# Keys and values of the last cross attention prepared inside and right behind the third layer's experts

**Profiler page.** How to read it: one execution, slowest core, us unless ns; L and a number is a source line. 1 busy time by engine, 2 the same in 40 slices (tenths; PEclk the granted TensorE clock), 3 DMA queues, 4 the chain that set the end, 5 groups by cost and what they waited for, 6 DMA issues and landing times.

```text
span 1216.5 us, 17418 instructions
## 1 busy us (share of the span) xinstructions
PE 883.6 (73%) x5755; PEld 689.4 (57%) x5755; DVE 674.6 (55%) x1521; ACT 505.1 (42%) x1068; POOL 531.2 (44%) x632
## 2 busy tenths in 40 slices
PE   4896599986997699999864999047771166378885
PEld 2674499754665466666543998036650055257763
DVE  2674524487675556666616443567757812356642
ACT  2574055564444154454330554034552022345542
POOL 3352244485464234444421543685535147534420
PEclk8898599988999799999975999558895579679997
DMA  5000254110000000000004222100004222300001
GB/s 211 2 14 22 89 187 107 50 42 22 1 1 25 0 1 5 5 5 6 9 10 162 61 65 49 30 26 10 1 1 150 63 65 38 78 1 2 1 1 35
DMA packets 42662, 50.30 MB, mean 41 GB/s; under 512 B 8000, under 2 KB 35776, under 8 KB 42192
## 3 DMA queue, kind: packets, MB, share of 16 engines
q1 hardware_dynamic: 35152, 37.59, 9.3%
q0 software_dynamic: 7424, 11.61, 4.5%
HBM read 36.43 MB, written 12.75 MB: 40 GB/s over the span
## 4 chain that ended last, share of the span: by engine, by line
PE 50%; DVE 23%; issue 10%; POOL 6%; ACT 6%; DMA 4%; POOLq 0%; DVEq 0%; SPq 0%; ACTq 0%
PE ps L1168 6%; PE ps L1181 6%; PE ps L638 3%; PE ps L1965 3%; PE ps L1976 3%; PE ps L680 2%; PE ps L1979 2%; DVE nmax L2187 2%; PE ps L626 2%; PE ps L1993 2%; PE ps L682 2%; PE ps L2009 2%; PE ps L703 2%; DVE queries_r L2155 1%; DVE nmax L765 1%
## 5 line engine op out<-in xcount | busy, mean ns | idle before, releaser
L1206 ACT ACTIVATE big<-ps,big 128x128 f32<-128x128 f32 x320 | 91.2, 368 | 114.8 <-PE ps L1168 114.8
L1122 POOL DMA_INDIRECT kblk<-rows,idx x80 | 82.3, 1028 | 128.5 <-PE ps L1152 70.0
L2220 POOL TENSOR_TENSOR keys_r<-big,cw 128x1024 fp32r<-128x1024 f32 x32 | 63.7, 1996 | 104.2 <-PE ps L1979 90.8
L2187 DVE TENSOR_REDUCE nmax<-ps 128x2 f32<-128x512 f32 x128 | 82.1, 683 | 43.4 <-PE ps L1965 42.4
L1168 PE MATMUL ps<-kblk,big 128*128 128x128 f32 x640 | 90.4, 286 | 4.0 <-issue 1.9
L349 POOL TENSOR_SCALAR rstd<-mv 128x2 f32<-128x2 f32 x48 | 11.3, 236 | 187.7 <-DVE mv L344 187.0
L1181 PE MATMUL ps<-big 128*128 128x128 f32 (+1 forms) x640 | 86.8, 279 | 0.8 <-DVE kblk L1251 0.4
L1168 PEld LDWEIGHTS ps<-kblk,big 128*128 128x128 f32 x640 | 81.0, 198 | 8.2 <-issue 6.2
L2110 ACT ACTIVATE big<-ps 128x1024 f32<-128x1024 f32 x64 | 64.6, 1023 | 47.8 <-PE ps L1979 47.8
L1181 PEld LDWEIGHTS ps<-big 128*128 128x128 f32 x640 | 78.8, 194 | 1.3 <-issue 0.6
L638 PE MATMUL ps<-xnT,big 128*128 128x256 f32 x192 | 61.1, 447 | 15.4 <-ACT big L720 8.6
(11 more groups left out here) (332 smaller groups left out, 2289.7 us busy)
## 6 DMA issues: line engine op xcount, KB each, us to landing
big<-in_experts SPq DMA_DIRECT2D x24, 578.0 KB, 5.9
results<-kblk SPq DMA_DIRECT2D x80, 64.0 KB
cw<-in_cols SPq DMA_DIRECT2D x1, 2143.0 KB, 14.3
big<-in_xw SPq DMA_DIRECT2D x3, 704.0 KB, 4.1
pT<-in_wide_w SPq DMA_DIRECT2D x1, 2048.0 KB, 9.2
kblk<-rows,idx POOLq DMA_INDIRECT x80, 2.6
x<-in_x SPq DMA_DIRECT2D x1, 1024.0 KB, 7.8
choice_sums_odd<-xn SPq DMA_DIRECT2D x1, 1024.0 KB, 15.7
```

The source lines that it names most:

```text
L1122: g.indirect_dma_start(tok_x[:, b % 4, :], None, self.rows, bass.IndirectOffsetOnAxis(ap=idx[:, b:b + 1], axis=0), bounds_check=N - 1, oob ...
L1206: ins = a.activation(tok_h[:, b % 2, c, :], ps[:, 2 + b % 2, 128 * c:128 * c + 128], self.gelu, bias=self.slot(b).bias1[:, c:c + 1])
L2187: v.tensor_reduce(nmax[:, n % 2, k, 2 * g:2 * g + 2], ps[:, k, :].rearrange("p (h k) -> p h k", h=2), X_AXIS, ALU.max, negate=True).then_i ...
```

**Starting point.**

- time, median of 3 runs: 1220.19 us (1218.03 to 1222.47)
- the profiled execution's own time: 1218.27 us
- its span: 1216.5 us
- granted TensorE clock, mean: 0.852
- PE busy: 883.6 us (73%)
- DVE busy: 674.6 us (55%)
- ACT busy: 505.1 us (42%)
- POOL busy: 531.2 us (44%)

**Task.**

```python
    def _L2_ffn_ref(x, gate_w, ln_w, ln_b, fc1s, b1s, fc2s, b2s):
        ...
        vals, idx = jax.lax.top_k(scores.T, k)        # k = 256 tokens for each of 8 experts
        ...
        h = jnp.einsum('knd,nfd->knf', y, fc1s) + b1s
        h = jax.nn.gelu(h, approximate=True)
        out = jnp.einsum('knf,ndf->knd', h, fc2s) + b2s
        out = out * kept_w[..., None]
        xf = xf.at[flat_idx].add(out.reshape(k * n, d))

    def _L3_xattn_ref(values, keys, query, fm_w, fm_b, fc_w, fc_b):
        def _feature_map(x, fm_w, fm_b):
            z = jnp.einsum('nshd,ed->nshe', x, fm_w) + fm_b
            return jnp.concatenate([jnp.exp(z), jnp.exp(-z)], axis=-1)
        ...
        v, k, q = (_feature_map(x, fm_w, fm_b) for x in (v, k, q))
        scores = jnp.einsum('nqhd,nkhd->nhqk', q, k) / jnp.sqrt(jnp.float32(EMBED))
        attn = jax.nn.softmax(scores, axis=-1)
        out = jnp.einsum('nhql,nlhd->nqhd', attn, v)
        out = out.reshape(N, S, HEADS * EXP_DIM)
        return out @ fc_w.T + fc_b
    ...
    x = x + _L2_ffn_ref(_layernorm(x, axis=-1), ...)
    x = x + _L3_xattn_ref(ctx_1024, ctx_1024, _layernorm(x, axis=-1), ...)
```

**Change tried.** GpSimd's zeroing of `v_all` for layer 3 is left out; VectorE zeroes its halves beside experts 2 and 6. The product for the raw keys waits for the last GELU in place of the last bias sum. The first part of the raw keys goes to `xnT`, the second to `q_raw`, and ScalarE's second part waits for the last bias sum in place of the first split. The first two of eight loads of the sums are cut in two, with a semaphore of their own for the second pair.

```diff
@@ class XAttn
-            def __init__(self, layer, order, pre, ln, pe_after=(), sync_after=None, pool_after=(), ahead=None):
+            def __init__(self, layer, order, pre, ln, pe_after=(), sync_after=None, pool_after=(), ahead=None, keys_after=(), act_after=()):
                 self.pe_after, self.pool_after, self.ahead = pe_after, pool_after, ahead
+                self.keys_after, self.act_after = keys_after or pe_after, act_after
...
+            def k_raw_at(self, part):
+                return q_raw if part == self.parts - 1 else xnT[:, :]
+
+            def dve_zero(self, v, e):
+
+                if e == 2:
+                    v.memset(self.v_all[:, 4:8, :, :], 0.0)
+                if e == 6:
+                    v.memset(self.v_all[:, 0:4, :, :], 0.0).then_inc(self.s.v_zeroing, 1)
...
             def pe_prepare(self, p):
                 s = self.s
+                p.wait_ge(s.w_in, 16 * self.q0 + 16)
+                for sm, value in self.keys_after:
+                    p.wait_ge(sm, value)
+                for t_ in range(4):
+                    p.matmul(ps[:, 2 + t_, :], self.wk[:, t_, :], K("ctxT2")[:, :, 0, :], start=True, stop=True).then_inc(s.k_raw, 1)
                 for sm, value in self.pe_after:
                     p.wait_ge(sm, value)
-                p.wait_ge(s.w_in, 16 * self.q0 + 16)
-                for t_ in range(4):
-                    p.matmul(ps[:, 2 + t_, :], self.wk[:, t_, :], K("ctxT2")[:, :, 0, :], start=True, stop=True).then_inc(s.k_raw, 1)
@@ act_prepare
                     if part > 0:
-                        a.wait_ge(s.k_split, self.q0 + part)
+                        for sm, value in self.act_after:
+                            a.wait_ge(sm, value)
                     for t_ in range(4):
                         a.wait_ge(s.k_raw, 4 * self.q0 + t_ + 1)
-                        dst = q_raw[:, 512 * t_:512 * t_ + 512]
+                        dst = self.k_raw_at(part)[:, 512 * t_:512 * t_ + 512]
@@ dve_prepare_keys
                     v.wait_ge(s.k_done, self.q0 + part + 1)
-                    linked(v, v.tensor_scalar(q_upper.bitcast(I32), q_raw.bitcast(I32), -4096, K("split_sign")[:, 1:2].bitcast(I32),
+                    raw_k = self.k_raw_at(part)
+                    linked(v, v.tensor_scalar(q_upper.bitcast(I32), raw_k.bitcast(I32), -4096, K("split_sign")[:, 1:2].bitcast(I32),
                                               ALU.bitwise_and, ALU.bitwise_xor))
-                    v.scalar_tensor_tensor(k_split[:, part, :, :].rearrange("p t n -> p (t n)"), q_raw, K("split_all")[:, 1:2], q_upper,
+                    v.scalar_tensor_tensor(k_split[:, part, :, :].rearrange("p t n -> p (t n)"), raw_k, K("split_all")[:, 1:2], q_upper,
@@ Choice.sync_rest
-                for k in range(4):
-                    sp.dma_start(x[:, 4 * k:4 * k + 4, :], sums[:, 4 * k:4 * k + 4, :]).then_inc(s.back[k], 16)
-                    sp.dma_start(xn[:, 4 * k:4 * k + 4, :], sums1[:, 4 * k:4 * k + 4, :]).then_inc(s.back[k], 16)
+                for at, n, landed in ((0, 2, s.back[0]), (2, 2, in_x), (4, 4, s.back[1]), (8, 4, s.back[2]), (12, 4, s.back[3])):
+                    sp.dma_start(x[:, at:at + n, :], sums[:, at:at + n, :]).then_inc(landed, 16)
+                    sp.dma_start(xn[:, at:at + n, :], sums1[:, at:at + n, :]).then_inc(landed, 16)
@@ Choice.dve
-            def dve(self, v):
+            def dve(self, v, beside):
...
                     if e + 1 < E:
                         self.dve_rows(v, e + 1)
+                    beside(v, e)
                     v.wait_ge(self.r.fc2_done, self.n0 + e + 1)
@@ build
-        pre3 = PreNorm(2, landed=[(c2.s.back[b // 2], 32) for b in range(B)], more=xn)
+        pre3 = PreNorm(2, landed=[(c2.s.back[0], 32), (in_x, 48)] + [(c2.s.back[b // 2], 32) for b in range(2, B)], more=xn)
         a3 = XAttn(3, 2, pre3, Norm(x, 1e-5, shifted=True), [(c2.s.biased, E)], sync_after=[(m2.s.logits, 6)],
-                   pool_after=[(c2.s.idx_done, 1)])
+                   keys_after=[(row_signals.gelu_done, sum(BLOCKS) + FC * E)], act_after=[(c2.s.biased, E)])
@@ vector
-            c2.dve(v)
+            c2.dve(v, a3.dve_zero)
@@ gpsimd
             c2.pool(g)
-            a3.pool_prepare(g)
             a3.pool(g)
```

**After the run.** New time over old: 0.9929, so faster.

| | before | after |
|---|---|---|
| time, median of 14 runs each | 1221.3 us (1215.48 to 1228.14) | 1213.61 us (1207.46 to 1217.8) |
| ratio | | 0.9929, 95% interval 0.9905 to 0.9953 |
| the profiled execution: time, span | 1218.27, 1216.5 us | 1213.17, 1211.4 us |
| granted clock, mean | 0.852 | 0.856 |
| DVE busy, POOL busy | 674.6, 531.2 us | 679.7, 529.4 us |

What follows compares the result with a forecast made beforehand. The prediction took the chain from the third layer's experts to the last cross attention to run through VectorE. First sum near 1045.3 against 1054.22 removes 8.9 us: 1220.2 - 8.9 = 1211.3; stated as 1211.4 us, between 1207.3 and 1215.5.

Steps and rivals of the forecast that it cites:

- nothing is gated by GpSimd: Ahead of the key splits: VectorE no longer waits for GpSimd's zeroes, which held it until 1043.68.
- VectorE's branch: Key splits before the last cross attention: raw keys at 1037.6, first split done 1041.3, second near 1045.0.
- The step that failed: the loads: Loads of x before the first sum: halved first loads, issued at 1041.91, land by about 1044.5 to 1045.5.
- the way to no gain: GpSimd's scatters: zeroings and first split hold them up 5.4 us, low clock lengthens some 3 us: 1219.7; same 0.06.
- The step that was missing: the clock: TensorE's wait for the first normalized block: some 9 us for 18 probably still loses the clock; if kept, 3 to 5 us lower.
- shift as a whole: Everything behind the first sum hangs on it and moves earlier with it, by 8.9 us.

**Why the prediction was right, and where two of its steps failed.**

The prediction was 1211.4 us, faster, from 8.9 us less (its sum gives 1211.3). Measured were 1213.61 us against 1221.3 in the same series, a ratio of 0.9929, or 8.7 us less (5.7 to 11.6). Direction and size hold; in the traces, however, the size is made up of one step that was too large and one that was missing. Below, a scatter is the indirect DMA by which GpSimd adds 128 rows of an expert to one of the sums in DRAM; the first sum is VectorE's addition of the first tiles that SyncE loads back from them; and places are counted from the layer's first scatter, since executions of one kernel reach it up to 4.9 us apart.

**The main cause.** GpSimd's zeroing of the values' buffer, 4.10 us behind its last scatter, kept VectorE from the key splits until 1043.68 in the trace before; the splits then ended last ahead of the first sum. With this zeroing alone moved to VectorE's waits inside the experts, the first sum started 6.1 us earlier (51.88 from the first scatter against 57.96) and the kernel took 1213.93 us against 1223.26, a ratio of 0.9933 (0.9900 to 0.9967). With the zeroing alone put back on GpSimd, and the rest of the change kept, the first sum was only 2.6 us earlier than before the change and the time 1221.07 us against 1223.26, no difference that can be told. This was foreseen as "nothing is gated by GpSimd".

**VectorE's branch.** The prediction had VectorE through both splits near 1045.0, in place of 1054.04. It was: 48.65 us behind the first scatter, which is 1044.9 in the time of the trace before, 9.1 us less. Two small errors cancel in it: the first raw keys were there 0.8 us earlier than before, not 0.4, and the first mask step (the integer step with which a split begins) took 1.57 us, not 1.28. The zeroing on VectorE took 1.76 us a half, where the prediction had 2.05, in its waits for the experts' products; a scatter beside it took 1.56 us as ever, and the seventh expert's first scatter stood at 36.75 as before (36.77). In two of seven profiles with the zeroing moved a gather near the first half landed late and cost 1.6 to 1.8 us ahead of the third expert's scatters; the three profiles with the zeroing on GpSimd don't have it, and no run shows whether the zeroing has to do with it.

**The step that failed: the loads.** The prediction kept the first load's issue at 1041.91 and let it land by 1045.5. The landing was sized rightly (2.7 us from the first issue to the first sum's data, where 2.6 to 3.6 were allowed), but the load was issued 2.5 us later (48.15 from the first scatter against 45.65), and the first sum waited 2.30 us for it; so 7.0 us were gained there and not 8.9. The cause is that VectorE's splits now run beside GpSimd's last two scatters, which took 2.18 and 3.44 us in place of 1.55. With the splits held back until the last scatter had landed, both took 1.55 us again and the load was issued at 45.65. The prediction named this contention, but only as the way to no gain, and gave it no term in the sum. There it had 5.4 us: 4.1 for the two zeroings, which cost nothing, and 1.28 for one split step, where the splits cost 2.5. Loads of full size cost another 0.7 to 0.9 us at the first sum. The second raw buffer is mostly hidden by the late load: VectorE is through the splits at 48.65 with the whole change and at 51.70 with the zeroing moved alone, but the first sums are only 0.9 us apart.

**The step that was missing: the clock.** The prediction had everything behind the first sum shift as a whole. In both profiles of before it takes 162.3 us from the first sum to the end, in both of after 159.7 and 159.9. From the granted clock in windows of 5 us (a window at 0.84 has 1.6 us at half, if the rest is at full), TensorE stands at half clock (1.2 GHz) for about 28.4 us behind the first sum before, in both profiles, and for 25.1 and 25.8 us after. The other kernels fit: about 19.5 us at half and 158.2 us to the end with loads of full size and with the zeroing moved alone, 20.8 and 158.6 with a wait that opened too early to keep the splits from the scatters, 21.1 and 159.0 with the mask step of the splits given a second tensor as input, 25.9 and 160.3 with the zeroing on GpSimd. So in the profiles of eight kernels a longer low stretch goes with a longer rest. That it is the cause is argued from this, as no run changes the clock alone. That the shorter wait of TensorE (11.57 us in place of 18.04) is what shortened it is not borne out: with the splits held back until the last scatter had landed TensorE waited 14.52 us and had one of the shortest low stretches, 19.9 us and 158.42 to the end. The timed runs can't settle it either. That same kernel's profile is 8.2 us under before from the first scatter to the end, its timed runs are 2.0 us under (5.4 less to 1.5 more), which the first sum's shift of 4.4 us accounts for alone. How much of the 2.6 us is in the median of the change stays open.

**Right by offsetting.** Ahead of the first sum 1.9 us less than forecast, behind it 2.6 us more in the profiles. That the two errors nearly cancel is luck. The absolute value is 2.2 us over the forecast: 1.1 us because the later series has the kernel before at 1221.3, not 1220.19, and 1.1 because the medians are 7.7 us apart and not 8.8.

The Trainium skill, "SBUF — State Buffer", section "Who interferes with whom", says that VectorE and GpSimd share a port pair as an exclusive lock, for which a VectorE instruction contends in a two-port mode, or, against a GpSimd instruction that reads SBUF, with two inputs from SBUF. The trace doesn't name modes; that the mask step runs in a two-port mode is argued from its 1.28 us against 2.29 with a second tensor as input. This case's traces agree where a scatter begins under such a step: it ended 1.42 us behind the mask step that was running (2.22 us) and 1.43 us behind the two-input step (2.38 us). The section also says that a VectorE instruction with at most one input from SBUF, outside such a mode, doesn't contend. The traces agree for the zeroing, which has no input (1.76 us beside a scatter of 1.56). They don't agree with the page's "the other **fully blocks**" for a mask step that begins inside a scatter: it took 1.57 us in place of 1.28, so it waited 0.29 us, and still ran to its end ahead of the scatter, which took 2.18.

**What to carry to other kernels.**

Before work is moved forward onto an idle engine, look at what else runs in its new place: here 9.1 us on VectorE's branch became 7.0 us at the join, because the splits, now earlier, held up the engine that feeds the other branch. Of a change in several parts, find the one on the chain first: one moved memset had 6.1 of the 7.0 us, and three further edits shared the rest. And compare stretches from a common event, with a second profile of before, where two executions of one kernel differ by half of the effect or more (996.26 and 1001.15 for the same instruction of the same kernel).

**What the runs showed of the hardware.**

- GpSimd's scatter (an indirect DMA of 128 rows, 1.55 us) is held up by some steps of VectorE. Begun under a mask step or under a two-input step, it ended 1.42 and 1.43 us behind that step's end. A mask step (one tensor input, 1.28 us alone for 2048 columns) that began 0.5 us into a scatter stretched it from 1.55 to 2.18 us, in each of the four profiles that have this order; a two-input step that began 0.5 us into one left it at 1.55 us, in one profile.
- With a two-input step running at its start (until 1045.69) and a mask step next (to 1047.02), a scatter took 3.44 us and ended at 1047.14. That is 1.45 us behind the two-input step, as above without a mask step next, and 0.12 us behind the mask step; so the runs don't show that the mask step added anything.
- A slower instruction can be the quicker choice on the chain: with the mask at 2.29 us in place of 1.28 to 1.57, the scatters lost 0.8 us in place of 2.5, and the first sum came 0.45 us earlier in the one profile. What it does to the whole time isn't shown.
- A semaphore increment of its own that stands behind GpSimd's scatters in the program doesn't say that they are done: it released VectorE at 1043.32, ahead of scatters that ran from 1044.70 and 1047.18. The semaphore of the last scatter's data does: with it VectorE was released at 1048.87, behind a scatter that ran from 1045.47 for 1.55 us.
